# The second cold group's two bursts of gathers wait for VectorE's one-hots instead of gather landings

## What was changed

The two waits of cold group 1 are replaced. Before, its first burst waits for the eight landings of group 0 and its second burst for the four landings of its own first. After, the first waits until VectorE has finished 13 of the one-hot places and the second until it has finished 18 (of 26 in all; places 1 to 8 are of hot group 0, 9 to 16 of hot group 1, the rest of hot group 2, and the 19th is the last that VectorE makes ahead of turning cold group 0). Cold groups 2 to 6 keep their waits for landings.

```diff
@@ -147,6 +147,7 @@
 BURST = 4
+FIRST_BURSTS = {0: 13, 4: 18}
 HOMES = 18
 SOON = 5
@@ -315,7 +316,9 @@
             for c in range(len(COLD)):
                 for k in range(KB):
                     n = c * KB + k
-                    if c > 0 and k % BURST == 0:
+                    if c == 1 and k in FIRST_BURSTS:
+                        pool.wait_ge(s_hot, FIRST_BURSTS[k])
+                    if c > 1 and k % BURST == 0:
                         b = c if k > 0 else c - 1
                         pool.wait_ge(s_rows[b], (k if k > 0 else KB) * DMA)
                     pool.indirect_dma_start(
```

## The program it belongs to

```python
e = jnp.stack([tbl_0[ids[:, 0]], tbl_1[ids[:, 1]], ..., tbl_39[ids[:, 39]]], axis=1)   # (2048, 40, 32)
iidx, jidx = jnp.triu_indices(40, k=1)
z = jnp.einsum('bpd,pde,bpe->bp', e[:, iidx, :], bilinear_matrices, e[:, jidx, :])     # (2048, 780)
h = jnp.concatenate([z, dense_ctx], axis=1)                                            # (2048, 796)
h = jnp.maximum(h @ W_top1 + b_top1, 0.0)                                              # 512
h = jnp.maximum(h @ W_top2 + b_top2, 0.0)                                              # 256
y = h @ W_top3
```

## The kernel as it stood

| | us |
|---|---|
| median of 3 runs (lowest to highest) | 145.79 (145.37 to 146.16) |
| the profiled execution's own time | 144.13 |
| its span on the slowest core, core 3 | 142.3 |
| spans of all cores | 132.4 to 142.3 |
| TensorE matmul busy, core 3 | 104.1 (73%) |
| VectorE busy, core 3 | 80.8 (57%) |
| GpSimd busy, core 3 | 54.8 (38%) |
| share of gathers' DMA and of gathers' issue in the chain that ended last | 23% and 21% |

### One profiled run, no edit

One profiled execution on the slowest core, in us unless ns is written; L12 is line 12 of the kernel. 1 busy time (PEld: TensorE's weight loads), 2 busy tenths in 40 slices (PEclk: granted clock), 3 DMA queues, 4 the chain that ended last, 5 costly groups with the idle time before them and its releaser, 6 DMA issues.

```text
span 142.3 us, 2615 instructions; the slowest of 8 cores (132.4 to 142.3 us)
## 1 busy us (share of the span) xinstructions
PE 104.1 (73%) x1124; PEld 55.4 (39%) x1124; DVE 80.8 (57%) x107; ACT 15.7 (11%) x33; POOL 54.8 (38%) x63
## 2 busy tenths in 40 slices
PE   0559708995097661988860898577689999999994
PEld 0524203552052330545420543333245565446880
DVE  0079995930447473668713475675375978981100
ACT  0470102010200001000100000500201003001133
POOL 2876018217475574747074746547200000000000
PEclk9999965899559999599998579999968999999999
DMA  2899999980000000001000100010000000000000
GB/s 45 215 214 231 293 310 296 341 262 15 14 14 12 14 13 10 9 9 16 9 9 9 14 13 11 9 14 14 9 0 0 5 0 0 5 0 5 0 0 0
DMA packets 6757, 8.75 MB, mean 61 GB/s; under 512 B 2133, under 2 KB 5326, under 8 KB 6618
## 3 DMA queue, kind: packets, MB, share of 16 engines
q1 hardware_dynamic: 4170, 7.08, 17.1%
q0 software_dynamic: 1792, 0.92, 4.7%
q10 hardware_dynamic: 784, 0.58, 1.5%
HBM read 8.58 MB, written 0.00 MB: 60 GB/s over the span
## 4 chain that ended last, share of the span: by engine, by line
PE 34%; DMA 24%; POOL 22%; issue 9%; DVE 6%; another core or an unknown queue 3%; ACT 1%; DVEq 0%
DMA rows<-cold_rows,idx 23%; POOL rows L321 21%; PE Y L370 12%; PE Z L388 10%; PE L L411 7%; DVE prod L574 4%; PE Y L411 3%; PE Y L422 2%; DMA idx_cold<-ids_cold 2%; DVE prod L564 1%; DVE prod L565 1%; PE Y L430 1%; ACT h L503 0%; ACT y_row L506 0%
## 5 line engine op out<-in xcount | busy, mean ns | idle before, releaser
L321 POOL DMA_INDIRECT rows<-cold_rows,idx x56 | 54.0, 965 | 43.6 <-DMA rows<-cold_rows,idx 31.7
L574 DVE TENSOR_TENSOR prod<-Y,xcols 128x1024 f32<-128x1024 f32 x42 | 49.4, 1216 | 21.6 <-PE Y L370 11.0
L370 PE MATMUL Y<-xcols,mats 32*128 32x256 f32 (+1 forms) x440 | 34.4, 449 | 26.7 <-DVE prod L574 18.7
L370 PEld LDWEIGHTS Y<-xcols,mats 32*128 32x128 f32 (+1 forms) x440 | 20.5, 195 | 39.4 <-issue 38.9
L388 PE MATMUL Z<-prod,sel 128*32 128x256 f32 x400 | 32.8, 419 | 2.4 <-issue 2.1
L388 PEld LDWEIGHTS Z<-prod,sel 128*32 128x32 f32 x400 | 12.2, 116 | 19.9 <-issue 12.2
L542 DVE TENSOR_SCALAR one<-idb,count 125x1024 f32<-125x1024 f16 (+2 forms) x34 | 17.7, 595 | 3.1 <-ACT idb L465 3.1
L411 PE MATMUL L<-z,w_sb 128*128 128x256 f32 x40 | 13.4, 435 | 0.0
L347 PE MATMUL L<-one,tab 125*32 125x256 f32 x132 | 11.9, 466 | 1.9 <-issue 1.9
L548 DVE STREAM_TRANSPOSE xcols<-rows 128x256 f32<-128x256 f32 x7 | 3.1, 439 | 14.6 <-DMA rows<-cold_rows,idx 14.6
L482 ACT ACTIVATE z<-Z 128x256 f32<-128x256 f32 (+1 forms) x7 | 2.7, 384 | 76.9 <-PE Z L388 59.9
(11 more groups left out here) (26 smaller groups left out, 24.6 us busy)
## 6 DMA issues: line engine op xcount, KB each, us to landing
w_sb<-w SPq DMA_DIRECT2D x1, 1792.0 KB
mats<-m_wide SPq DMA_DIRECT2D x1, 1216.0 KB
rows<-cold_rows,idx POOLq DMA_INDIRECT x56
mats<-m_wide SPq DMA_DIRECT2D x1, 896.0 KB, 11.0
tab<-tbl SPq DMA_DIRECT2D x7, 112.0 KB
mats<-m_wide SPq DMA_DIRECT2D x1, 576.0 KB, 8.2
w_sb<-w SPq DMA_DIRECT2D x1, 512.0 KB
tab<-tbl ACTq DMA_DIRECT2D x4, 112.0 KB
```

Source lines behind the costliest of these rows:

```text
L321: pool.indirect_dma_start(out=rows[:, c, k, :], out_offset=None, in_=cold_rows, in_offset=bass.IndirectOffsetOnAxis(ap=idx[:, n:n + 1], ax ...
L370: last = pe.matmul(Y[c:c + width, 2 * ((2 * s + pair) % RING) + bank, half * BLK:(half + 1) * BLK], mats[D * r:D * (r + 1), u * P + c:u * ...
L574: dve.tensor_tensor(prod[:, half, :, :].rearrange("p b (u c) -> p b u c", c=BLK), Y[:, pair:pair + 2, :].rearrange("p b (u c) -> p b u c", ...
```

## On the chip

Faster: a run takes 4.7% less time than it did.

| | before | after |
|---|---|---|
| median, us (lowest to highest, 4 runs each) | 145.58 (144.18 to 146.16) | 140.25 (137.78 to 143.34) |
| ratio after to before | | 0.953, 95% interval 0.938 to 0.968 |
| the profiled execution's own time, us | 144.13 | 137.78 |
| its span on core 3, the slowest, us | 142.3 | 136.0 |
| mean span of cores 0 to 3 and of cores 4 to 7, us | 138.5, 133.9 | 134.6, 128.8 |

The kernel is faster, by 4.7% going by the ratio. A chip's cores lie on two dies, 0 to 3 and 4 to 7. On each chip used here the same die has the longer spans in every kernel that was run there, and it sets the time; "the longer die" is that one. Executions in which a die ran disturbed are left out of ratios (the medians of all four would give 0.963) and of means by die unless a text says "over all", so some of these means rest on one execution, and the text says where.

The account below looks back on a forecast made before the run. The prediction took gathers to set the pace up to group 4's turn at 77.04 us, each burst waiting for the previous landing. With TensorE's 5.33 us wait going nearly whole, 145.8 less about 5.2 gave 140.6 us, range 137.5 to 143.8.

Parts of the forecast that it names:

- The bursts: GpSimd, cold group 1: first burst near 17 us, second issued by 27 to 28, group 2 about 5 us ahead of 37.89.
- The sum: Whole kernel: 145.8 us less about 5.2, or 140.6 us, range 137.5 to 143.8.
- TensorE's wait of 5.33 us: TensorE, between look-ups ending at 34.03 us and 39.36 us: the wait goes nearly whole.
- the pace of the gathers: Up to group 4's turn at 77.04 us gathers set the pace; VectorE idles 7.77 us before group 1, 5.50 before group 4.
- Everything behind shifts alike: All work behind TensorE's 5.33 us wait moves earlier by the same amount, as group 4's wait does.
- The way to the other side: Twelve gathers open among loads: look-ups end some 7 us later, TensorE's clock drops, near 147.5 us; chance of slower 0.06.

## Afterwards

### Why the prediction was right, and which of its steps were not

**The main cause.** The kernel before releases group 1's two bursts of gathers by landings that come late under the table, matrix and weight loads; released by one-hots, they go out at 17.06 and 22.62 us instead of 20.79 and 31.66, group 2 starts at 33.27 instead of 37.89, and each later burst, which still waits for the landing before it, moves with it. That is what made the kernel faster (145.58 to 140.25 us). The two variants that part the effects show it. With group 2 alone held back to 37.2 to 39.0 us, and group 1 turned as early as in the changed kernel, the time was 1.016 times that of the kernel before. With group 1's turn alone put some 7 us later and the gathers left early, the mean span of the shorter die (of each chip's two dies, cores 0 to 3 and 4 to 7, the one with the shorter spans in every kernel) was 128.6 us against 128.2 in the changed kernel and 133.2 before. Over all variants the shorter die's spans follow group 2's start nearly one for one. The table has means over four cores of one profiled execution, ordered by group 2's start on the shorter die. It mixes three chips, on which the kernel before has 133.9, 133.4 and 133.2 us on the shorter die; for the dash there is no comparable mean.

| kernel | group 2 starts, us: shorter, longer die | span, us: shorter, longer die |
|---|---|---|
| before | 37.8, 37.8 | 133.9, 138.5 |
| group 2 held back | 37.4, 38.4 | 132.0, 139.7 |
| first burst alone by a one-hot | 34.8, 34.8 | 130.6, 137.0 |
| second burst alone by a one-hot | 33.8, 33.7 | 130.3, – |
| changed | 33.2, 32.9 | 128.8, 134.6 |
| turn of group 1 held back | 32.7, 32.2 | 128.6, 133.9 |
| changed, run again on another chip | 32.4, 32.5 | 127.6, 135.6 |
| no wait in group 1 | 30.2, 30.0 | 125.9, 137.8 |

From the first row to the last the start moves 7.6 us and the shorter die's span 8.0. The longer die, which sets the time, falls with it as far as the changed kernel, but not in the last row.

**The bursts.** The prediction put group 1's first burst near 17 us, the end of the second's issue at 27 to 28, its landing 5.7 us later and group 2's start some 5 us early. On core 3, the slowest, the first burst started at 17.06, the second was issued by 27.46, group 2 started 5.81 us behind that, 4.6 us early. All of this held.

**The sum.** The prediction took about 5.2 us off, to 140.6 us, range 137.5 to 143.8: measured 140.25, and 140.38 in a later set of runs. But the term it came from was the wrong one. The prediction read the gain from TensorE's wait of 5.33 us ahead of the matmuls behind group 1's turn, which was to go nearly whole because the look-ups end at 34.03 us. In the changed kernel the look-ups on core 3 ended at 36.49, and the matmuls came 2.9 us earlier, not 5.2, while core 3's span fell by 6.3 us. On the shorter die the wait did go nearly whole (3.99 to 0.49 us on core 7) and the matmuls came 4.2 to 5.2 us earlier, yet the gain does not hang on them: with the turn held back they came later than in the kernel before, at a granted clock of 0.50 to 0.56 against 1.00 in the changed kernel, and that die's span stayed. The wait that pays is the one that the prediction named first and did not put into its sum, the pace of the gathers. It moved 4.6 us, which happens to be near the 5.2 of the sum, so that the hit is partly luck.

**Everything behind shifts alike.** The prediction let all that follows group 1 move by the same amount. That is true of the shorter die, where VectorE still waits 6 to 8 us for group 3 in the changed kernel. On the longer die only part of it arrives: group 4 is turned 4.1 to 5.4 us earlier on its four cores, and their spans end 2.7 to 6.3 us earlier. Cores 0 to 2 still wait for group 4, but core 3's wait ahead of it, 5.50 us before, is gone, not moved: the chain leaves the gathers at 58.8 us instead of 77.4, and behind that it runs into waits that the profile puts down to "another core or an unknown queue" (3.77 us at 60.90, 3.52 us at 94.10). In the mean that die gained 3.9 us where the shorter gained 5.1, and 4.0 against 5.0 in the later set of runs on another chip.

**The way to the other side.** The prediction feared that more gathers among the loads land group 0 and the loads late. With no waits at all ahead of group 1's gathers something like it came: 145.15 us, against 143.85 before. But on that run's shorter die group 0 was turned at 21.0 us as ever, and on core 5 of the longer die it came at 30.56 us because TensorE's look-ups crawled (9 matmuls in 13.2 us where the other die did 84), not because DMA was slower (304 and 309 GB/s). The changed kernel escapes most of this; its gathers pause 3.4 us ahead of group 1's first burst. That the pause is the reason was not tried.

### What to carry to other kernels

In a chain of transfers that wait for each other, the first late link sets all that follow: release it by an event that is early and known, and read the gain from the start of the next link, not from the engine that idles nearest. An idle engine with slack behind it gives nothing back: here some 7 us of delay put there by hand moved the shorter die's mean span by 0.4 us. Look at every die before a wait is dropped entirely: without group 1's waits one die gained 7.5 us and the other, which sets the time, 1.6 us, less than the 4 us that the changed kernel gives it.

### What the runs showed of the hardware

A burst of gathers landed 2.4 us after its last gather began when no loads ran, and 6.5 us under loads of some 300 GB/s (2.41 and 6.50 us in the chain of the changed kernel; 8.02 and 6.35 us under the loads in the chain of the kernel before). The Trainium skill's page "DMA: Bandwidth & Descriptors", section "Anatomy of one DMA — SWDGE (gpsimd) path", gives about 2.0 us as the fixed cost of a DMA issued by GpSimd. Without loads the trace is near it, 2.41 us counted from the start of the last gather; under them the measured 6.5 us decides.

On one die of each chip, and on that die alone, TensorE and VectorE stand still for times that the profile can't explain: VectorE waited 16.1 us in all on core 3 of the changed kernel for a releaser that the profile calls "remote", without naming an engine or a queue, 9.4 before, and not at all on cores 4 to 7. On core 3 VectorE's last such wait ended at 97.65 us in the changed kernel and at 102.42 in the kernel before, 2.3 and 2.5 us after the last gather began, and none comes behind. TensorE's early look-ups stood still longest, with matmuls 0.7 to 2.2 us apart, when 16 gathers went out in a row beside the loads. What the engines lack there is not settled; the traces name no releaser, and no run here isolates one.
